# Second graph-attention layer: weigh both ends' rows first, turn the sums, multiply by stacked head weights; logits turn rows where they lie

**Trace summary.** The page is one execution under the profiler, slowest core; times in us unless marked ns, Lnnn a source line. Parts: engine busy times, 40 slices in busy tenths (PEclk is TensorE's granted clock), DMA queues, the critical chain, the costliest instruction groups (busy, mean ns, idle before and its releaser), DMA issues.

```text
span 4698.7 us, 40464 instructions
## 1 busy us (share of the span) xinstructions
PE 3487.7 (74%) x11204; PEld 1812.9 (39%) x11204; DVE 3347.7 (71%) x4041; ACT 1770.9 (38%) x2747; POOL 3181.5 (68%) x3166
## 2 busy tenths in 40 slices
PE   7999997846788726757888886887787777877640
PEld 4444443734333623423333333333333332433320
DVE  5897665078777138984787775996998799699740
ACT  3666665324665200025666664113112211311230
POOL 7777777774777777407777777755674766677276
PEclk9999998568999555578999998558777876877675
DMA  5333343312311531112111114005741771474000
GB/s 112 110 109 109 123 117 97 101 22 68 109 58 45 174 104 48 47 36 83 39 49 44 33 26 42 29 5 43 37 36 43 32 36 32 49 36 38 32 13 12
DMA packets 214701, 279.34 MB, mean 59 GB/s; under 512 B 89813, under 2 KB 145205, under 8 KB 211973
## 3 DMA queue, kind: packets, MB, share of 16 engines
q0 software_dynamic: 102592, 65.70, 17.5%
q1 hardware_dynamic: 111940, 211.70, 13.9%
HBM read 112.10 MB, written 139.37 MB: 54 GB/s over the span
## 4 chain that ended last, share of the span: by engine, by line
DVE 27%; PE 25%; issue 21%; POOL 17%; ACT 7%; DMA 3%; DVEq 1%; SPq 0%; ACTq 0%; POOLq 0%
POOL r L2686 8%; PE ps L627 8%; DVE r L1969 5%; POOL h_tab L2668 4%; POOL out L2668 4%; DVE r L1387 2%; DVE r L1268 2%; DVE r L1873 2%; DVE r L1850 2%; ACT r L1803 2%; PE ps L1943 1%; ACT r L1786 1%; DVE r L1846 1%; PE ps L965 1%; DVE r L790 1%
## 5 line engine op out<-in xcount | busy, mean ns | idle before, releaser
L2686 POOL DMA_INDIRECT r<-agg_tab,small x588 | 570.0, 969 | 367.7 <-issue 197.3
L2715 POOL DMA_INDIRECT r<-x_in,r x392 | 408.7, 1043 | 129.2 <-issue 119.1
L2660 POOL DMA_INDIRECT r<-x_tab,small x392 | 398.4, 1016 | 130.4 <-issue 129.0
L1724 PE MATMUL ps<-r,wt 128*128 128x512 f32 x496 | 287.9, 664 | 137.8 <-ACT r L1795 136.6
L2668 POOL DMA_INDIRECT x_tab<-r,small x196 | 203.0, 1036 | 218.6 <-ACTq L1544 156.5
L1943 PE MATMUL ps<-l,stage 32*128 32x512 f32 x1176 | 332.8, 892 | 10.7 <-DVE alpha L1961 10.3
L1846 DVE TENSOR_TENSOR r<-r 128x512 f32<-128x512 f32 x248 | 171.9, 693 | 189.1 <-ACT r L1786 188.4
L1803 ACT ACTIVATE r<-r,wt 128x512 f32<-128x512 f32 x248 | 179.0, 722 | 310.7 <-DVE r L1873 310.7
L1961 DVE TENSOR_TENSOR alpha<-ps,r 128x1024 f32<-128x1024 f32 x196 | 237.8, 1213 | 80.4 <-PE ps L1943 55.5
L1738 PE MATMUL ps<-r,wt 128*128 128x512 f32 x496 | 278.8, 646 | 21.3 <-DVE r L1856 21.3
L2668 POOL DMA_INDIRECT h_tab<-r,small x196 | 209.5, 1069 | 117.6 <-issue 62.1
(11 more groups left out here) (389 smaller groups left out, 8655.5 us busy)
## 6 DMA issues: line engine op xcount, KB each, us to landing
h_tab<-r SPq DMA_DIRECT2D x49, 512.0 KB, 3.9
r<-x_in SPq DMA_DIRECT2D x49, 256.0 KB, 3.0
x_tab<-stage SPq DMA_DIRECT2D x49, 256.0 KB, 4.1
x1d_tab<-stage SPq DMA_DIRECT2D x49, 256.0 KB, 4.3
r<-x1d_tab SPq DMA_DIRECT2D x49, 256.0 KB, 2.7
ht_dram<-r SPq DMA_DIRECT2D x7, 1792.0 KB, 7.8
r<-ht_dram SPq DMA_DIRECT2D x7, 1792.0 KB, 7.7
agg_tab<-stage SPq DMA_DIRECT2D x21, 448.0 KB, 2.5
```

The lines of the kernel that those rows point to most:

```text
L1724: mm(ps[:, 2 * s, :], gate(W_HH, 1), gx[par][s] if m < n else gh[s], start=True, stop=True)\
L2660: nc.gpsimd.indirect_dma_start(rows(t), None, table, bass.IndirectOffsetOnAxis(ap=index(t), axis=0)).then_inc(done, 16)
L2686: nc.gpsimd.indirect_dma_start(rows(t), None, table, bass.IndirectOffsetOnAxis(ap=index(t), axis=0)).then_inc((got_even, got_odd)[t // BT ...
L2715: nc.gpsimd.indirect_dma_start(rows_x[:, t, d * XF:(d + 1) * XF], None, x, bass.IndirectOffsetOnAxis(ap=ends[:, t:t + 1], axis=0)).then_in ...
```

**Timings so far.**

| what | value |
|---|---|
| median of three runs | 4692.73 us (4691.14 to 4694.77) |
| the profiled execution, its own time | 4700.55 us |
| its span | 4698.7 us |
| TensorE matmul busy | 3487.7 us, 74% of the span |
| VectorE busy | 3347.7 us, 71% |
| GpSimd busy | 3181.5 us, 68% |
| ScalarE busy | 1770.9 us, 38% |

**Computes.**

```python
def _gat_conv(h, src, dst, W, a_src, a_dst, b):
    xh = (h @ W.T).reshape(N, H, C)
    alpha_s = jnp.sum(xh * a_src[None], axis=-1)
    alpha_d = jnp.sum(xh * a_dst[None], axis=-1)
    e = jax.nn.leaky_relu(alpha_s[src] + alpha_d[dst], NEG_SLOPE)
    m = jax.ops.segment_max(e, dst, num_segments=N)
    ex = jnp.exp(e - m[dst])
    s = jax.ops.segment_sum(ex, dst, num_segments=N)
    alpha = ex / (s[dst] + 1e-16)
    out = jax.ops.segment_sum(xh[src] * alpha[:, :, None], dst, num_segments=N)
    return jnp.mean(out, axis=1) + b
...
for W, a_s, a_d, cb, g, lb in layers:
    h = h + jax.nn.relu(_layer_norm(_gat_conv(h, src, dst, W, a_s, a_d, cb), g, lb))
```

**Patch.** In the second layer, the values stage multiplies the 64 features of both ends' rows by their attention weights for the four heads, adds the two ends, turns the sums (4 tiles of edges by 256 values in a group, 49 groups), and multiplies them by head weights stacked two by two, accumulating over heads in TensorE's memory. ScalarE moves the turned sums and the results. The far ends' rows come from a new copy, h1r_dram, that gat_post of the first layer stores. The logits stage turns the gathered rows where they lie, and no longer stages them or stores ht_dram. To make room, r1 and r2 exchange roles in the later stages. Loops over blocks in both stages are written out.

```diff
 def gat_logits1():
             def sp_(sp):
+                for b in range(EB):
+                    past(sp, s_lg, QB * (b - 1))
+                    sp.dma_start(ht[b % 2][:, :, :, 1, :], h1d_dram[b].rearrange("p (q h c) -> p q h c", q=QB, h=2))\
+                        .then_inc(s_inh[b % 2], 16)
-                        sp.dma_start(stg[slot], r1[:, bass.ds(b * (BT * HF), BT * HF)])\
-                            .then_inc(s_in[slot], 16)
...
-                    sp.dma_start(blk(ht_dram[l], b), ht_flat[slot]).then_inc(s_st, 16)
...
             def pe_(pe):
+                for b in range(EB):
+                    pe.wait_ge(h1_in, b + 1)
+                    for q in range(QB):
+                        past(pe, s_ht, QB * b + q - 1)
                         for h in range(2):
+                            first = (b * BT + 4 * q + 2 * h) * HF
+                            t = tr(ps[:, q % 2, h * P:(h + 1) * P], r1[:, first:first + P], ident)
+                        t.then_inc(s_tr, 1)
...
 def gat_values1():
+            def sp_(sp):
+                for b in range(EB):
+                    past(sp, s_far, QB * (b - 1))
+                    sp.dma_start(stg[b % 2], h1r_dram[b]).then_inc(s_in[b % 2], 16)
             def pe_(pe):
+                def product(g):
+                    pe.wait_ge(s_ut, g + 1)
+                    past(pe, s_y, g - 1)
+                    for t in range(4):
+                        for j in range(2):
+                            m = mm(ps[:, 4 + g % 2, t * HF:(t + 1) * HF], mix_t[g % 2][:, (2 * t + j) * P:(2 * t + j + 1) * P],
+                                   wt[:, W_XW[1] + 2 * j * HF:W_XW[1] + 2 * j * HF + HF], start=j == 0, stop=j == 1)
+                    m.then_inc(s_mm, 1)
+                for g in range(G):
+                    pe.wait_ge(s_u, g + 1)
+                    past(pe, s_ut, g - 1)
+                    for c in range(8):
+                        w = tr(ps[:, 2 * (g % 2) + c // 4, c % 4 * P:(c % 4 + 1) * P], mix[g % 2][:, c * P:(c + 1) * P],
+                               ident)
+                    w.then_inc(s_tr, 1)
+                    if g:
+                        product(g - 1)
+            def act_(act):
+                    a(y64_of[1][:, :, 4 * g:4 * g + 4].rearrange("p f t -> p t f"),
+                      ps[:, 4 + g % 2, 0:4 * HF].rearrange("p (t f) -> p t f", f=HF), ACT.Identity).then_inc(s_y, 1)
...
+                    a(mix_t[g % 2].rearrange("p (k c) -> p k c", k=2), ps[:, 2 * (g % 2):2 * (g % 2) + 2, :],
+                      ACT.Identity).then_inc(s_ut, 1)
             def dve_(dve):
+                def weighed(g, buf, rows, d, done):
+                    v.tensor_tensor(buf[g % 2].rearrange("p (t h f) -> p t h f", h=HEADS, f=HF),
+                                    rows.unsqueeze(2).broadcast_to([P, 4, HEADS, HF]),
+                                    alv[:, 4 * g:4 * g + 4, d, :].unsqueeze(3).broadcast_to([P, 4, HEADS, HF]),
+                                    ALU.mult).then_inc(done, 1)
...
+                    v.tensor_tensor(mix[g % 2], mix[g % 2], own[g % 2], ALU.add).then_inc(s_u, 1)
...
-                    v.tensor_reduce(y64[:, :, bass.ds(b * BT + 2 * j, 2)].rearrange("p f t -> p t f"),
-                                    prod[g].rearrange("p (t f u) -> p t f u", t=2, f=HF),
-                                    AX.X, ALU.add).then_inc(s_y, 1)
...
 def gat_post(l):   # on the sync engine
+                        if u >= 3 and u % 2:
+                            after(sp, s_eb, u - 1)
+                            sp.dma_start(h1r_dram[b - 1], r1[:, (b - 1) * BT * HF:b * BT * HF]).then_inc(rows_kept, 16)
+                if l == 0:
+                    after(sp, s_eb, N)
+                    sp.dma_start(h1r_dram[EB - 1], r1[:, (EB - 1) * BT * HF:EB * BT * HF]).then_inc(rows_kept, 16)
+                    sp.wait_ge(rows_kept, 16 * EB)
 # GpSimd, ahead of the gather of the sources' rows
+            pool.wait_ge(rows_kept, 16 * EB)
```

More of the change, by code:

```diff
@@ L108, in build @@
         agg_tab = dram("agg_tab", (EP + P, XF), F32)
-        ht_dram = [dram(f"ht_dram{l}", (EB, P, QB * 512), F32) for l in range(2)]
+        h1r_dram = dram("h1r_dram", (EB, P, BT * HF), F32)
         h0d_dram = dram("h0d_dram", (EB, P, QB * 256), F32)
@@ L206, in build @@
         out_done = sem("out_done")
+        rows_kept = sem("rows_kept")
         agg_stored, put_out = sem("agg_stored"), sem("put_out")
@@ L242, in prep_dve_ @@
             v.memset(dcol(D_EPS), EPS)
-            turned = r3[:, 2 * T:2 * T + 256].rearrange("p (f h) -> p f h", h=HEADS)
             dve.wait_ge(ld, 64)
[L245 to L249, removed]
+            for j in range(2):
+                m = v.tensor_copy(wt[HF:P, W_XW[1] + 2 * j * HF:W_XW[1] + 2 * j * HF + HF],
+                                  wt[HF:P, W_XW[1] + 256 + (2 * j + 1) * HF:W_XW[1] + 256 + (2 * j + 2) * HF])
             m.then_inc(prep_dve, 1)
-            dve.wait_ge(prep_dve, 1)
-            v.tensor_copy(wt[:, W_XW[1]:W_XW[1] + 256], turned.rearrange("p f h -> p (f h)"))
             dve.wait_ge(prep_pe, 1)
@@ L910, in carry_pe @@
             ntl["pe_d"] += 1
-        y64_of = [x_[:, 0:T * HF].rearrange("p (f t) -> p f t", t=T) for x_ in (r2, r1)]
-        y64 = y64_of[1]
+        y64_of = [x_[:, 0:T * HF].rearrange("p (f t) -> p f t", t=T) for x_ in (r2, r2)]
         rows64 = r1[:, 0:T * HF].rearrange("p (t f) -> p t f", f=HF)
-        xg = r1[:, 0:T * HF].rearrange("p (d t f) -> p d t f", d=2, f=XF)
+        xg = r2[:].rearrange("p (d t f) -> p d t f", d=2, f=XF)
         SB = BT * XF
-        x1rows = r2[:, 0:T * XF].rearrange("p (t f) -> p t f", f=XF)
+        x1rows = r1[:, 0:T * XF].rearrange("p (t f) -> p t f", f=XF)
         stg = [stage[:, s * BT * HF:(s + 1) * BT * HF] for s in range(2)]
@@ L1021, in gat_logits0, with gat_logits1, past @@
             return sp_, pe_, act_, dve_, sems
[L1023 to L1028, removed]
+        def gat_logits1():
+            sems = phase_sems("g1", "inh0 inh1 tr ht lg l12")
+            s_inh = sems[0:2]
+            s_tr, s_ht, s_lg, s_l12 = sems[2:]
             phase_over(sems)
-            ahead_ht = 2 * l
+            def past(eng, done, n):
+                if n > 0:
+                    eng.wait_ge(done, n)
@@ L1032, in sp_ @@
             def sp_(sp):
-                def load(b, slot):
-                    if l == 1:
-                        sp.dma_start(stg[slot], r1[:, bass.ds(b * (BT * HF), BT * HF)])\
-                            .then_inc(s_in[slot], 16)
[L1037 to L1047, removed]
-                    sp.dma_start(blk(ht_dram[l], b), ht_flat[slot]).then_inc(s_st, 16)
[L1049 to L1060, removed]
+                for b in range(EB):
+                    past(sp, s_lg, QB * (b - 1))
+                    sp.dma_start(ht[b % 2][:, :, :, 1, :], h1d_dram[b].rearrange("p (q h c) -> p q h c", q=QB, h=2))\
+                        .then_inc(s_inh[b % 2], 16)
@@ L1062, in pe_ @@
             def pe_(pe):
                 mm, tr = nc.tensor.matmul, nc.tensor.transpose
[L1065 to L1071, removed]
-                        for h in range(2):
[L1073 to L1090, removed]
-                        else:
[L1092 to L1097, removed]
@@ L1099, in pe_, with logits @@
-                loop(pe, EB, body)
+                def logits(b, q):
+                    pe.wait_ge(s_ht, QB * b + q + 1)
+                    past(pe, s_l12, b - 1)
+                    for h in range(2):
+                        o = ps[:, 4 + b % 2, (2 * q + h) * 24:(2 * q + h) * 24 + 24]
+                        mm(o, ht[b % 2][:, q, h, 0, :], dv[:, D_RS[1]:D_RS[1] + 24], start=True, stop=False)
+                        m = mm(o, ht[b % 2][:, q, h, 1, :], dv[:, D_RD[1]:D_RD[1] + 24], start=False, stop=True)
+                    m.then_inc(s_lg, 1)
@@ new lines, in pe_ @@
+                for b in range(EB):
+                    pe.wait_ge(h1_in, b + 1)
+                    for q in range(QB):
+                        past(pe, s_ht, QB * b + q - 1)
+                        for h in range(2):
+                            first = (b * BT + 4 * q + 2 * h) * HF
+                            t = tr(ps[:, q % 2, h * P:(h + 1) * P], r1[:, first:first + P], ident)
+                        t.then_inc(s_tr, 1)
+                        if q == 0:
+                            pe.wait_ge(s_inh[b % 2], 16 * (b // 2) + 16)
+                        else:
+                            logits(b, q - 1)
+                    logits(b, QB - 1)
@@ L1101, in act_ @@
             def act_(act):
                 a = nc.scalar.activation
-                def body(b, half, slot):
-                    act.wait_ge(s_free, b + 1)
+                for b in range(EB):
                     for q in range(QB):
                         act.wait_ge(s_tr, QB * b + q + 1)
[L1108 to L1116, removed]
+                        past(act, s_lg, QB * (b - 1))
```

(144 more changed lines are left out.)

**Forecast.** VectorE was taken to bound the second layer's values stage, GpSimd's gather and a tail to end the logits stage. 4692.7 - 13 (tail) - 69 (values) = 4611 us; predicted 4612 us, between 4596 and 4632.

**Outcome.** The kernel now needs 1.8% less time.

The changed kernel took 4608.99 us in the median of four runs (4605.91 to 4617.09), the kernel before 4693.33 us, also of four: a ratio of 0.9823, 95% interval 0.9806 to 0.9840. In a later batch of five runs it took 4601.3 us beside 4692.4 us, 0.9807 (0.9793 to 0.9820). The profiled execution took 4617.09 us, with a span of 4615.2 us; the span of before was 4698.7, so 83.5 us are to be found.

What follows compares the result with a forecast made beforehand.

Steps and rivals of the forecast that it cites:

- fewer VectorE operations in the second layer's values: Second layer's values stage, bound by VectorE: 182 us in place of 251, 69 us less.
- The model stage: First layer's values stage as pattern: 3.4 to 3.55 us per group, 49 groups about 172 us, start and drain about 10.
- The way to be slower that had been named: Values stage: TensorE keeps half clock, 260 us, and new stores slow GpSimd's scatter some 20 us; about 4709 us; slower 0.02.
- The logits' tail: Behind the gather's last block: staging load 4.87 us, most of 3.44 us behind it, final store 5.84 us removed; about 13 us.
- The added stores: After the first layer: 6.4 MB of stores and a barrier wait, beside GpSimd's long scatter and gather; counted as nothing.
- GpSimd's position scatter "near 1950 us": Beside the values stage: scatter finishes near 1950 us, before earlier rows call for it, so later stages move forward whole.

**Why the prediction was right, and where a step of it failed.**

**The main cause: fewer VectorE operations in the second layer's values.** The forecast was that this stage is bound by VectorE before and after, and would go from 251 to about 182 us, 69 us less. It went from 251.5 to 185.0, 66.5 us less, of 83.5 us in all. Before, VectorE did two products and two reductions of 1024 values for four tiles of edges; after, two products and one addition, 147 in place of 196. The rows of the kernel before:

```profile
L1277 DVE TENSOR_TENSOR stage<-ps,alpha 128x1024 f32<-128x1024 f32 x98 | 119.4, 1223 | 20.2 <-DVE r L1268 13.8 <-PE ps L1254 5.1
L1268 DVE TENSOR_REDUCE r<-stage 128x1024 f32 (+1 forms) x98 | 118.0, 1210 | 0.0
```

With a quarter of the kernel before's VectorE work cut (every second reduction shortened from 64 features to 4) and everything else left, its stage fell by 47.9 us and the kernel from 4695.31 to 4647.04. With one more operation for each four tiles in the changed kernel, its stage grew by 53.6 us and the kernel to 4662.46. Both directions give about 1 us for an operation, so most of the gain is the count, which pays with the reload and the old matmuls still in place. The other 18.6 us of the 66.5 no run separates. The rows point to closer spacing: before, a pair of operations took 2.57 us (251.5 us over 98 pairs), 1.28 each, and VectorE stood idle 20.2 us ahead of its products, mostly for its own reduction; after, three take 3.55, 1.18 each.

**The model stage.** The first layer's values stage, which already had the new form, was taken as the model: 3.4 to 3.55 us for a group and 10 us of start and drain. The changed stage measured 3.55 us and 11 us. The start is TensorE's: at granted clock 0.50 its products and transposes follow each other without a pause in the changed kernel's chain of waits,

```profile
1771.48 3.31 PE ps L1197 x16
1774.79 1.71 PE ps L1205 x8
1776.50 3.31 PE ps L1197 x16
```

so a group takes 5.0 us, more than VectorE's 3.55. After 21.6 us the clock is 1.00 and TensorE falls behind VectorE. The way to be slower that had been named, TensorE at 0.50 throughout, did not come about; at 5.0 us a group, 49 groups would have taken 246 us, an estimate, and the stage would have kept nearly all its old time.

**The logits' tail.** Forecast: 13 us, from a staging load, the pause behind it and the last store. Measured: 11.5 us between the kernels' traces, and 10.6 us in paired runs with the two loads behind the gather and the store alone put back into the changed kernel. The term was oversized by some two microseconds. The load, the pause and the store together were 14.15 us, but the last logits products and their copy used to run beside the store and now end the stage: from the last block's first transpose to the end of the products 14.9 us (1682.17 to 1697.11), where it had been 12.1 us from the first transpose to the store (1697.21 to 1709.35). The pause of 3.44 us was a second load: the old kernel issued the load of the destinations' turned rows at 1689.6, behind the gather, and it landed after 7.5 us, just ahead of the first transpose at 1697.21. The changed kernel issued its last one at 1634.8, well ahead. So the rows put this part of the gain down to loading earlier, and not to the absent staging load.

**The added stores.** 6.4 MB of stores after the first layer were counted as nothing. GpSimd's scatter of the first layer's rows, which runs beside them and sets the path there, took 209.5 us of busy time in both kernels, 1069 ns for each of its 196 operations. That held.

**The step that failed: GpSimd's position scatter "near 1950 us".** It was taken at its old rate of 985 ns. It ran at 1404 ns in the mean and ended at 2020.5 us although it began 6.7 us earlier. Two kinds of VectorE work slowed it. During the values stage 102 of its 196 operations took 1.48 us each; in the kernel before, also with half of its reductions shortened, 129 took 0.96 us each there, and with a fourth VectorE operation in each group of the changed kernel 119 took 1.68 us. That makes about 53 of the 82 us more. Another 22 us or so came from VectorE's scan behind the stage, which the late scatter now runs into, and the rest from what follows it:

```profile
1945.37 26.44 DVE L1356 TENSOR_TENSOR_SCAN r<-nst,r 128x3136 f32<-128x3136 f32 x4 [4.79 <-SPq L170]
1946.06 6.77 POOL L2630 DMA_INDIRECT pos_tab<-small  x1 [0.32 <-issue]
1953.13 6.28 POOL L2630 DMA_INDIRECT pos_tab<-small  x1 [0.30 <-issue]
```

Four operations begun during the scan took 6.27 to 6.77 us each. In the kernel before the scatter had ended at 1944.8 us, and the scan began at 2030.1. The slower rate stood in the profile before: in the first layer's values stage, the model of the sum, GpSimd was busy 61.50 us with 42 operations, 1.46 us each. The total was not hurt, because the next scatter's first rows were not ready before about 2015.8 us, and the gathers behind it still ended at 2815.4 us, 17 us before the load that starts the next stage (22 us before the change). But the 156.5 us of slack that GpSimd had in front of that scatter are gone.

**What stays unexplained** is the rest of the difference: 6.7 us came from an earlier end of the gather of the sources' rows, which no part of the change was shown to cause. Traces with the same code up to there differ by as much: the changed kernel ended this gather at 1682.1 and 1684.8 us in two traces, and at 1689.1 us in the trace with the added VectorE operation, which comes later. The kernel before ended it at 1688.7 us. Executions of the same changed kernel lay between 4599.28 and 4617.09 us. So it is partly luck that the forecast of 4612 us came within 3 us of 4608.99: stage and tail gained 78 us where 82 had been forecast, and these 6.7 us made up for it.

**What to carry to other kernels.**

Where VectorE sets a stage's pace, count its full-width operations per unit of work and multiply by their spacing in a stage of the same form, not by their length; here the count (three instead of four), the 3.4 to 3.55 us of a group and 10 us for the ends gave 182 us, within 2% of the 185.0 measured. Check that the engines that take over the work fit behind VectorE at the clock they will really have. And look at who runs beside the stage: an engine with slack may lose it to operations of a new kind without the end showing it, and its rate too can be read from the stage of the same form.

**What the runs showed of the hardware.**

GpSimd's indirect DMA issues were delayed by VectorE operations that read both operands from SBUF, the on-chip memory. In the changed kernel's timeline an issue that begins just after such an operation (1900.94 behind 1900.85) takes 1.96 us; one that begins just before the next such operation (1903.21, ahead of 1903.27) takes 0.98. Beside the scan, whose four operations of about 6.6 us read both operands from SBUF as well, issues took 6.27 to 6.77 us. The kernel before had a product with one operand in PSUM, and reductions with one operand, in that place, and issues of 0.95 us:

```profile
1899.15 1.22 DVE L1277 TENSOR_TENSOR stage<-ps,alpha 128x1024 f32<-128x1024 f32 x1 [0.22 <-DVE r L1268]
1899.61 0.95 POOL L2655 DMA_INDIRECT pos_tab<-small  x1 [0.30 <-issue]
1900.29 1.21 DVE L1268 TENSOR_REDUCE r<-stage 128x1024 f32 x1
...
1900.86 0.96 POOL L2655 DMA_INDIRECT pos_tab<-small  x1 [0.30 <-issue]
```

The Trainium skill, page "SBUF — State Buffer", section "Who interferes with whom", says that a VectorE instruction with two SBUF inputs contends with a GpSimd instruction that reads SBUF, and one with at most one SBUF input, outside the 2-port performance modes, does not. By that rule, the trace agrees: in the values stage an issue, which reads its indices from SBUF, took 1.48 and 1.68 us with three and four such operations in a group, 0.96 us with none. VectorE itself lost nothing visible, its operations staying at 1.22 us.

TensorE's granted clock differed between two stages with the same TensorE instructions. With three VectorE operations in a group TensorE was busy 130.26 of 163 us and the clock was 1.00, its level of 2.4 GHz. With four, the same instructions lay over 217 us, TensorE was busy 185.86 us of it, and the clock was 0.70 in the mean, between the two levels. In one group there TensorE stood idle 1.71 us for VectorE's addition, where with three operations it was 0.72 us; the eight transposes that followed took 1.97 us and the 16 product instructions 3.52, where with three operations they took 1.09 and 1.90.
